# A change of order on VectorE and ScalarE at three places of a state-space and expert kernel

## The chip, the cores and the metric

The kernel runs on one core of a Trainium2 chip. The metric is the device time of one execution in microseconds (us); lower is better.

## The reference

The input x has 2 sequences of 2048 tokens with 256 features. Two layers follow each other, each added to x after a layer norm:

```python
x = x + layernorm(mamba_and_mlp(layernorm(x)))
x = x + layernorm(experts(layernorm(x)))
```

The first layer normalizes again, projects to z (512), xb, B (128 each), C (512) and dt (8 heads), and runs a recurrence over the tokens:

```python
state = state * exp(dt * A) + (dt * x_t) outer B_t     # per head, 64 x 64
y_t = state @ C_t
y = y + D * x_t;  y = rmsnorm(y * silu(z)) @ W_out
out = y + gelu(h @ fc1_w + fc1_b) @ fc2_w + fc2_b + residual
```

The second layer gives each token to 2 of 8 experts, chosen by a softmax over 8 logits. An expert is silu(x w1) * (x w2) times w3, 176 wide. A shared branch of the same form, 352 wide, is added for every token.

## The kernel before, in words

The 4096 tokens are 32 tiles of 128, in 8 blocks of 4. The program is written out by hand, with one instruction stream for each engine and semaphores between them. Each engine works strictly in the order in which its stream is written.

**First layer, one block after the other.** For block i, TensorE makes the projections of the normalized input. The wide ones are made as three matmuls of split operands (`three`, lines 496 to 498): the input hsT is cut by VectorE into an upper part (`split_made`, line 932) and the rest (`split_low`, line 938), and ScalarE copies the upper part (line 1413). Tile by tile, the narrow projections go through `xbd_of` (line 489) and VectorE's `take_xbd` (line 918). VectorE copies parts of C with `take_ct` (line 923), works out dt, and copies partsT (line 1058), from which TensorE broadcasts the decays (line 614). VectorE scans over these (line 1066). After it come the gelu branch and the four tiles of the recurrence. Each tile ends with an output projection on TensorE (`out_proj`) and two steps on VectorE:

- `finish_a(i, c)`, lines 975 to 978: the sum into the buffer o, and its statistics. GpSimd makes a scale of them (`finish`, lines 1648 and 1649).
- `finish_b(i, c)`, lines 983 to 985: o is shifted and scaled, added to x, and the statistics of x are taken. It reads the one buffer o, so it has to stand ahead of the next `finish_a`.

At the end of block i, VectorE's order is `take_xbd(i+1, 0)`, `finish_b(i, 2)`, `take_xbd(i+1, 1)`, the split of hsT with `low_y` (line 991) between its halves, and `take_ct(i+1, 0)`. Block i+1 begins with `take_xbd` 2 and 3 and two short steps of dt, then `finish_a(i, 3)` and `take_ct(i+1, 1)`.

**Routing.** TensorE does the shared branch in parts (`halves(q, m)`, then `down(q)`, line 732), while VectorE works out the routing. Between them stand four groups of 16 matmuls, `inverse(0)` to `inverse(3)` (line 750), whose result VectorE turns into the tables gidx and sidx (lines 1268 to 1276). TensorE's order at the end is `halves(3, 1)`, `halves(3, 2)`, `inverse(3)`, `down(3)`. `gate_sh(3, 2)` (line 1178) multiplies the last third of the shared branch, which `down(3)` needs. GpSimd gathers the tokens of an expert tile by gidx (line 1749) and scatters the results by sidx (line 1763). TensorE turns each gathered tile (line 756) and runs 71 expert tiles.

**Last stage.** Blocks 4 to 7 of the shared branch are made beside the last layer norm. VectorE's `mix(u)` (lines 1325 to 1339) adds the two experts' results and the shared branch for two tiles, 2u and 2u+1. ScalarE's `squares` (line 1604) sum the squares of tiles. GpSimd's `last_scales(g)` (lines 1774 to 1781) makes mean and scale of four tiles, once all four are squared. ScalarE's `norm_four(g)` (line 1598) scales them, VectorE's `last_adds(g)` (line 1347) adds them to x, and SyncE stores. The loads of a tile's data wait until the tile eight places earlier has been squared.

Of the kernel before, what the change touches and what calls it, by code (L numbers as in the profile page):

```python
# [23 lines left out]
CH = 4  # L24
# [52 lines left out]
def build(nc, x, w_in, w_out, fc1, fc2, w12, w3, cst, rows, sel, out):  # L77
# [10 lines left out]
    with ExitStack() as ctx:  # L88
# [116 lines left out]
        def x_of(t):  # L205

            return xa[:, t // CH % RING * CH + t % CH, :]
# [147 lines left out]
        def rows_of(m):  # L355
            return P if m < SM - 1 else SL
# [516 lines left out]
        def _(dve):  # L873
# [97 lines left out]
            def finish_a(i, c):  # L971

                t = i * CH + c
                dve.wait_ge(o_done, i * 4 + c + 1)
                dve.tensor_tensor(o[:], OB[c % 2][:, 0:DM], ub[:, c, :], ALU.add).then_inc(o_used, 1)
                dve.wait_ge(o_used, i * 4 + c + 1)
                ch.link(dve.bn_stats(st3[:], o[:]))
                dve.bn_aggr(mv3[:], st3[:]).then_inc(st3_ready, 1)  # L978

            def finish_b(i, c):  # L980
                t = i * CH + c
                dve.wait_ge(r3_ready, i * 4 + c + 1)
                ch.link(dve.tensor_scalar(o[:], o[:], mv3[:, 0:1], r3[:, 1:2], ALU.subtract, ALU.mult))
                ch.link(dve.tensor_tensor(x_of(t), x_of(t), o[:], ALU.add))
                dve.bn_stats(stf[:, c, :], x_of(t)).then_inc(x1_ready, 1)
                dve.wait_ge(x1_ready, t + 1)
# [13 lines left out]
            for i in range(NB):  # L1000
# [8 lines left out]
                if i == 0:  # L1009
                    dve.wait_ge(s_fc1, 16)  # L1010
                    split(*fc1_split[0], 3)
                if i > 0:
                    finish_a(i - 1, CH - 1)
                take_ct(i, 1)
                dve.wait_ge(e_ready, i + 1)
# [116 lines left out]
                    low(0)  # L1132
                if i < NB - 1:
                    take_xbd(i + 1, 0)
                finish_b(i, CH - 2)
                if i < NB - 1:
                    take_xbd(i + 1, 1)
                    dve.wait_ge(hst_ready, i * 2 + 4)
# [30 lines left out]
            def gate_sh(q, m):  # L1169

                dve.wait_ge(h2_done, 3 * q + m + 1)
                u = 3 * q + m
                if m < SM - 1:
                    dve.wait_ge(sil_ready, 2 * q + m + 1)
                if u >= 4:
                    dve.wait_ge(w3_done, 2 * ((u - 4) // 3 + 1))
                half = hs_sh[:, m, :] if m < SM - 1 else hs3[:, q, :]
                dve.tensor_tensor(he_sh[0:rows_of(m), u % 4, :], half, H2[m][0:rows_of(m), :], ALU.mult).then_inc(hes_ready, 1)
# [85 lines left out]
            one_hots(2)  # L1264
            one_hots(3)
            gate_sh(3, 1)
            dve.wait_ge(inv_done, 2 * NT // KT1)
            rc.mark(dve.tensor_scalar(dst[:, 0, :], I[:, 0:SJ], -2.0 * P, 2.0 * TOK, ALU.mult, ALU.add))
            rc.link(dve.tensor_scalar(dst[:, 1, :], I[:, 0:SJ], 0.0, None, ALU.is_equal))
# [4 lines left out]
            rc.link(dve.tensor_scalar(dst[:, 3, :], base[:], -1.0, None, ALU.add))  # L1274
            rc.link(dve.tensor_tensor(dst[:, 1, :], dst[:, 1, :], dst[:, 3, :], ALU.mult))
            dve.tensor_tensor(sidx[:], dst[:, 2, :], dst[:, 1, :], ALU.add).then_inc(sidx_ready, 1)
            gate_sh(3, 2)

            gj = grid.rearrange("p (j e) -> p j e", e=NE)
            link(dve.tensor_tensor(gj, ends.unsqueeze(1).broadcast_to([P, SJ, NE]),  # L1280
# [61 lines left out]
            def last_adds(g):  # L1342

                for s in range(g * CH, (g + 1) * CH):
                    t = late_tile(s)
                    dve.wait_ge(nrm_ready, s + 1)
                    dve.tensor_tensor(x1_of(t), x1_of(t), acc[:, s % AL, :], ALU.add).then_inc(out_ready, 1)
# [29 lines left out]
            last_adds(4)  # L1377
            mix(12)
            mix(13)
            last_adds(5)  # L1380
            mix(14)
            mix(15)
            last_adds(6)
            last_adds(7)
# [2 lines left out]
        def _(act):  # L1387
# [218 lines left out]
            def squares(*tiles):  # L1606

                for s in tiles:
                    square(s)
# [17 lines left out]
            norm_four(3)  # L1627
            squares(18, 19, 20, 21)
            silu_sh(7, 1)
            norm_four(4)  # L1630
            squares(22, 23)
            squares(24, 25)
            norm_four(5)
            squares(26, 27, 28, 29)
            norm_four(6)
            squares(30, 31)
            norm_four(7)

        @block.gpsimd
# [191 lines left out]
```

## Time and profile before

| | us |
|---|---|
| median of 3 runs | 918.26 |
| lowest and highest | 918.12, 919.94 |
| the profiled execution | 920.04 |
| its span, first to last instruction | 918.2 |

| engine | busy us | share of the span |
|---|---|---|
| TensorE, matmuls | 863.1 | 94% |
| VectorE | 632.1 | 69% |
| GpSimd | 544.6 | 59% |
| ScalarE | 418.6 | 46% |

The mean granted TensorE clock was 0.985 of full speed. The first layer takes about the first 580 us of the span, the routing goes on to 669, the expert tiles to 851, and the last stage to the end. A busy share is an average over all of them. The chain of waits is followed back from the last instruction, at each step to what released it, and so it says which engine sets the end in each stretch.

### The profile page before, as it was taken

The page shows a single profiled execution, that of the slowest core. Times are in us where ns is not written, and L with a number is a line of the kernel's source. Part 1 is how long each engine was busy: PE and PEld are TensorE (multiplying, and loading weights), DVE is VectorE, ACT ScalarE, POOL GpSimd, SP SyncE. Part 2 cuts the span into 40 slices and gives each one's busy share as a digit, 9 for nine tenths or more (in the row PEclk, how much of TensorE's full clock was granted, in tenths as well). Part 3 has the DMA queues.
Part 4 walks back from the last instruction along what each step waited for, and adds up shares of the span by engine and source line. Part 5 has one row for each costly group of instructions (what it writes and reads, how often), then busy time and mean ns, then how long its engine had stood idle before and what let it go on. Part 6 is the DMA issues. An engine that isn't in the chain of part 4 may idle for free.

```text
span 918.2 us, 14570 instructions
## 1 busy us (share of the span) xinstructions
PE 863.1 (94%) x4912; PEld 680.2 (74%) x4921; DVE 632.1 (69%) x1363; ACT 418.6 (46%) x837; POOL 544.6 (59%) x695
## 2 busy tenths in 40 slices
PE   3899999999999999999999999799889999999992
PEld 2669778778778778778778778678667777777781
DVE  4997977877877886886886886978713322333686
ACT  2753653553553553553553552562233333333364
POOL 2288298288288298298298278300157777776343
PEclk9999999999999999999999999899999999999997
DMA  8000100100100100100000032250533322233684
GB/s 266 1 1 1 47 1 1 46 1 1 47 1 1 47 1 1 47 1 1 1 1 1 1 123 64 80 145 24 177 104 104 103 101 102 101 103 98 237 269 153
DMA packets 40714, 59.74 MB, mean 65 GB/s; under 512 B 4631, under 2 KB 31095, under 8 KB 40399
## 3 DMA queue, kind: packets, MB, share of 16 engines
q1 hardware_dynamic: 31003, 36.18, 12.4%
q0 software_dynamic: 6816, 18.62, 6.1%
q10 hardware_dynamic: 2836, 4.18, 1.4%
q8 instruction: 34, 0.56, 0.2%
q14 instruction: 25, 0.20, 0.1%
HBM read 36.55 MB, written 22.41 MB: 64 GB/s over the span
## 4 chain that ended last, share of the span: by engine, by line
PE 65%; DVE 14%; POOL 5%; ACT 4%; issue 3%; DMA 2%; SPq 0%; ACTq 0%; DVEq 0%; POOLq 0%
PE W L783 9%; PE Y L645 6%; PE W L496 4%; PE W L498 4%; PE W L497 4%; PE O L823 3%; PE Y L823 3%; PE W L462 3%; PE I L627 3%; PE I L756 2%; PE X L634 2%; ACT acc L1598 2%; PE X L790 2%; PE W L672 2%; PE O L672 1%
## 5 line engine op out<-in xcount | busy, mean ns | idle before, releaser
L1749 POOL DMA_INDIRECT xl<-normed_x,gidx x71 | 70.0, 985 | 87.9 <-DVE gidx L1273 66.6
L783 PE MATMUL W<-w_s,he_sh 128*128 x284 | 96.0, 460 | 1.7 <-ACT he_sh L1571 1.7
L1066 DVE TENSOR_TENSOR_SCAN mid<-X,ident 128x512 f32<-128x512 f32 x64 | 77.6, 1221 | 19.5 <-PE X L614 17.6
L1763 POOL DMA_INDIRECT routed_y<-ob,sidx x71 | 70.3, 990 | 29.6 <-issue 18.6
L496 PE MATMUL W<-split_h,split_w 128*128 128x512 f32 x176 | 81.1, 461 | 4.9 <-ACT split_h L1413 4.1
L1489 ACT ACTIVATE ygn<-yg 128x512 f32<-128x512 f32 x32 | 20.2, 631 | 142.2 <-POOL yg L1734 142.2
L1290 DVE TENSOR_TENSOR he_sh<-he_sh,W 128x176 f32<-128x176 f32 x71 | 24.0, 338 | 86.7 <-ACT he_sh L1562 78.5
L1562 ACT ACTIVATE he_sh<-W 128x176 f32<-128x176 f32 x71 | 22.5, 317 | 112.4 <-PE W L783 112.4
L498 PE MATMUL W<-split_h,split_w 128*128 128x512 f32 x176 | 69.5, 395 | 0.0
L645 PEld LDWEIGHTS Y<-xdt,M 128*128 128x128 f32 x512 | 59.6, 191 | 13.4 <-issue 9.2
L783 PEld LDWEIGHTS W<-w_s,he_sh 128*128 128x128 f32 x284 | 53.6, 190 | 21.2 <-issue 2.4
L497 PE MATMUL W<-split_h,split_w 128*128 128x512 f32 x176 | 68.9, 391 | 0.0
L645 PE MATMUL Y<-xdt,M 128*128 128x128 f32 (+1 forms) x512 | 64.0, 278 | 0.8 <-DVE M L1080 0.8
L1708 POOL TENSOR_TENSOR g_lo<-mid,g_hi 128x512 fp32r<-128x512 f32 x48 | 61.2, 1305 | 2.4 <-ACT g_hi L1463 2.4
L1104 DVE TENSOR_TENSOR S<-S,X 64x256 f32<-64x256 f32 x64 | 26.7, 418 | 44.6 <-POOL S L1720 43.6
L1648 POOL TENSOR_SCALAR r<-mv 128x1 f32<-128x1 f32 x32 | 7.4, 233 | 68.5 <-DVE mv L978 67.2
L1655 POOL COPY nw<-mvb 128x4 f32<-128x4 f32 x8 | 1.5, 192 | 74.6 <-DVE mvb L883 74.6
L1460 ACT ACTIVATE mid<-W,cs 128x512 f32<-128x512 f32 x64 | 43.4, 678 | 3.2 <-PE W L498 2.5
L1730 POOL TENSOR_TENSOR dx<-t,dx 128x512 f32<-128x512 f32 x32 | 41.7, 1304 | 2.4 <-DVE t L1111 1.6
L1734 POOL TENSOR_TENSOR yg<-dx,sz 128x512 f32<-128x512 f32 x32 | 41.5, 1297 | 2.5
L496 PEld LDWEIGHTS W<-split_h,split_w 128*128 128x128 f32 x176 | 33.8, 192 | 10.4 <-issue 5.3
L1080 DVE TENSOR_TENSOR M<-W,mid 128x512 f32<-128x512 f32 x64 | 41.0, 682 | 0.6
(318 smaller groups left out, 2659.9 us busy)
## 6 DMA issues: line engine op xcount, KB each, us to landing
yl<-routed_y SPq DMA_DIRECT2D x32, 256.0 KB, 3.8
xa<-x SPq DMA_DIRECT2D x8, 512.0 KB, 3.9
w_s<-w SPq DMA_DIRECT2D x1, 2816.0 KB, 11.0
mixed_x<-xa SPq DMA_DIRECT2D x5, 512.0 KB, 2.9
xa_rest<-mixed_x SPq DMA_DIRECT2D x5, 512.0 KB, 6.2
out<-xa_rest SPq DMA_DIRECT2D x20, 128.0 KB, 3.4
normed_x<-v SPq DMA_DIRECT2D x4, 512.0 KB, 2.9
normed_x<-hs_sh SPq DMA_DIRECT2D x4, 512.0 KB, 2.8
```

Of the source, the lines that this page charges most:

```text
L496: pe.matmul(bk[:, :], a, b, start=(k == 0), stop=False)
L497: pe.matmul(bk[:, :], a_lo, b, start=False, stop=False)
L498: mm = pe.matmul(bk[:, :], a, b_lo, start=False, stop=(k == KD - 1))
L645: mm = pe.matmul(Y[:, lo * HD:(lo + n) * HD], M[:, c % 2, h, :], xdt[:, c % 2, lo * HD:(lo + n) * HD], start=True, stop=True)
L783: mm = pe.matmul(bk[:, 0:w], xT[:, k, :], w12_s[:, k, cols], start=(k == 0), stop=(k == KD - 1))
L823: mm = pe.matmul(YO[q % 2][:, 0:DM], heT[:, q % 2, k, :], w3_s[:, bass.ds(e * 2 + k, 1), :].rearrange("p s d -> p (s d)"), start=(k == 0), ...
L1066: dve.tensor_tensor_scan(L[:, h, :], X[(h + 1) % 2][:, :], ident4[:, :, :].rearrange("p c t -> p (c t)"), 0.0, ALU.mult, ALU.add).then_inc ...
L1460: act.activation(g32[:, f, :], W[(f + 2) % 3][:, :], ACT.Gelu_apprx_tanh, bias=f1b[:, f:f + 1]).then_inc(gelu_ready, 1)
L1708: pool.tensor_tensor(g_lo[:, f, :], g32[:, f, :], g_hi[:, f, :].bitcast(F32), ALU.subtract).then_inc(glo_ready, 1)
L1730: pc.link(pool.tensor_tensor(dx[:], t2[:], dx[:], ALU.add))
L1749: pool.indirect_dma_start(xl[:, n % XL, :], None, xn_dram, column(gidx, n)).then_inc(s_g[n % XL], 16)
L1763: pool.indirect_dma_start(yr_dram, column(sidx, n), ob[:, n % 4, :], None).then_inc(s_sc[n % 4], 16)
```

## The change

Three changes of order; no instruction is added or taken away.

- `finish_b(i, 2)` of blocks 0 to 6 stands in the next block's part, directly ahead of `finish_a(i, 3)`. In the last block it stays.
- `gate_sh(3, 2)` stands ahead of the wait for `inverse(3)`, no longer behind sidx.
- In the last stage VectorE does `mix(14)` ahead of `last_adds(5)`. ScalarE does `squares(22, 23)` ahead of `norm_four(4)`, and `squares(30, 31)` ahead of `norm_four(6)`.

```diff
@@ -1010,6 +1010,7 @@
                 if i > 0:
+                    finish_b(i - 1, CH - 2)
                     finish_a(i - 1, CH - 1)
                 take_ct(i, 1)
@@ -1132,7 +1133,8 @@
                 if i < NB - 1:
                     take_xbd(i + 1, 0)
-                finish_b(i, CH - 2)
+                else:
+                    finish_b(i, CH - 2)
                 if i < NB - 1:
                     take_xbd(i + 1, 1)
@@ -1264,6 +1266,7 @@
             gate_sh(3, 1)
+            gate_sh(3, 2)
             dve.wait_ge(inv_done, 2 * NT // KT1)
@@ -1274,7 +1277,6 @@
             dve.tensor_tensor(sidx[:], dst[:, 2, :], dst[:, 1, :], ALU.add).then_inc(sidx_ready, 1)
-            gate_sh(3, 2)
@@ -1377,8 +1379,8 @@
             mix(13)
+            mix(14)
             last_adds(5)
-            mix(14)
             mix(15)
@@ -1627,13 +1629,12 @@
             silu_sh(7, 1)
+            squares(22, 23)
             norm_four(4)
-            squares(22, 23)
             squares(24, 25)
             norm_four(5)
-            squares(26, 27, 28, 29)
+            squares(26, 27, 28, 29, 30, 31)
             norm_four(6)
-            squares(30, 31)
             norm_four(7)
```

## Rows read from the trace of the kernel before

**Rows 1.** The page's part 4: the chain that ended last, by engine.

```profile
PE 65%; DVE 14%; POOL 5%; ACT 4%; issue 3%; DMA 2%; SPq 0%; ACTq 0%; DVEq 0%; POOLq 0%
```

**Rows 2.** The chain, 158 to 184 us: start, us, what.

```profile
165.07 0.43 DVE xbd L918
...
168.40 1.07 ACT split_h L1413
...
182.11 0.43 DVE partsT L1058
182.62 0.59 PE W L496
```

**Rows 3.** Timeline of VectorE, 157 to 184 us: start, us, instruction, [idle before <-releaser].

```profile
158.02 1.11 DVE L983 TENSOR_SCALAR o<-o,mv,r 128x256 f32<-128x256 f32 x1
...
163.70 0.41 DVE L983 TENSOR_SCALAR o<-o,mv,r 128x256 f32<-128x256 f32 x1 [0.63 <-POOL r L1649]
...
170.92 0.18 DVE L978 BATCH_NORM_AGGREGATE mv<-st 128x2 f32<-128x6 f32 x1
171.27 0.69 DVE L923 COPY cT<-W 128x512 f32<-128x512 f32 x1 [0.16 <-PE W L498]
```

**Rows 4.** Timeline of TensorE, 155 to 186 us.

```profile
161.37 1.94 PE L489 MATMUL X<-win_s,hsT 128*128 128x264 f32 x8
...
169.60 0.47 PE L496 MATMUL W<-split_h,split_w 128*128 128x512 f32 x1 [0.57 <-ACT split_h L1413]
```

**Rows 5.** Timeline of GpSimd, 154 to 186 us.

```profile
171.19 0.19 POOL L1648 TENSOR_SCALAR r<-mv 128x1 f32<-128x1 f32 x1 [7.53 <-DVE mv L978]
```

**Rows 6.** Timeline of VectorE, 636 to 680 us.

```profile
659.72 0.23 DVE L1268 TENSOR_SCALAR one_j<-I 128x72 f32<-128x72 f32 x1 [1.71 <-PE I L750]
...
661.61 0.68 DVE L1178 TENSOR_TENSOR he_sh<-hs,X 96x512 f32<-96x512 f32 x1
```

**Rows 7.** Timeline of TensorE, 636 to 680 us.

```profile
662.34 4.55 PE L732 MATMUL O<-w_sh,he_sh 128*128 128x256 f32 x12 [2.66 <-DVE he_sh L1178]
666.72 2.76 PE L732 MATMUL Y<-w_sh,he_sh 128*128 128x256 f32 x12
669.32 0.38 PE L756 MATMUL I<-cs,xl 128*128 128x128 f32 x2
```

**Rows 8.** Busy time by stretch: us and busy of each engine, granted clock, DMA.

```profile
663.00:666.00 3.00, 3.00 (x8) 2.37 (x8) 1.21 (x4) 0.00 (x0) 2.39 (x3) 0.50 0.15 44
667.00:670.00 3.00, 2.71 (x14) 2.12 (x12) 0.00 (x0) 0.26 (x1) 2.39 (x3) 1.00 0.40 108
...
670.00:675.00 5.00, 3.61 (x13) 2.21 (x14) 0.68 (x2) 2.31 (x7) 3.17 (x4) 1.00 0.72 207
```

**Rows 9.** Timeline of GpSimd, 636 to 680 us: the first two gathers.

```profile
662.03 2.03 POOL L1749 DMA_INDIRECT xl<-normed_x,gidx  x1 [66.56 <-DVE gidx L1273]
664.37 0.95 POOL L1749 DMA_INDIRECT xl<-normed_x,gidx  x1 [0.30 <-issue]
```

**Rows 10.** Tile xl, 664.3 to 665.4 us: from issue to landing.

```profile
DMA to landing us min/median/max: 2.7/2.7/2.7
```

**Rows 11.** Timeline of VectorE, 846 to 918 us.

```profile
901.80 1.90 DVE L1347 TENSOR_TENSOR xa<-xa,acc 128x256 f32<-128x256 f32 x4 [1.18 <-ACT acc L1598]
903.62 0.87 DVE L1329 SCALAR_TENSOR_TENSOR acc<-yl,cw,O 128x256 f32<-128x256 f32 x2
...
905.36 0.86 DVE L1329 SCALAR_TENSOR_TENSOR acc<-yl,cw,Y 128x256 f32<-128x256 f32 x2
```

**Rows 12.** Timeline of ScalarE, 846 to 918 us.

```profile
901.17 2.07 ACT L1598 ACTIVATE acc<-acc,r 128x256 f32<-128x256 f32 x4 [1.73 <-POOL r L1781]
...
905.80 0.19 ACT L1604 ACTIVATION_READ_ACCUMULATOR yl<-acc 128x1 f32 x1
907.27 2.07 ACT L1598 ACTIVATE acc<-acc,r 128x256 f32<-128x256 f32 x4 [1.29 <-POOL r L1781]
...
913.15 2.07 ACT L1598 ACTIVATE acc<-acc,r 128x256 f32<-128x256 f32 x4 [3.01 <-POOL r L1781]
```

**Rows 13.** Timeline of GpSimd, 846 to 918 us: statistics of groups 5 and 7.

```profile
897.05 0.58 POOL L1774 TENSOR_SCALAR r<-sm 128x4 f32<-128x4 f32 x1 [2.99 <-ACT yl L1604]
...
910.22 0.19 POOL L1774 TENSOR_SCALAR r<-sm 128x4 f32<-128x4 f32 x1 [2.99 <-ACT yl L1604]
```

## The prediction

> **What bounds the kernel now.** I read the page first: the chain that ended last runs 65% through TensorE, 14% through VectorE, and smaller parts through GpSimd and ScalarE [rows 1]. So TensorE sets the end over most of the span, but the change touches no matmul. It can only pay where the chain leaves TensorE. I therefore looked at three places: the boundary between two blocks, the stretch in which the gather's indices are made, and the last 30 us.
>
> At a block boundary the chain of waits goes from VectorE's copy of tile 1's projections (165.07) over the split of the next block's input and ScalarE's rounding (168.40) to TensorE's first split matmul, and then back through VectorE until partsT is copied (182.11), which releases TensorE at 182.62 [rows 2]. VectorE has just one pause in it, 0.16 us ahead of the copy of cT, where TensorE is late [rows 3]. The reader is to see that VectorE sets the end of this stretch of 17.5 us, although TensorE is the busier engine. The same rows repeat at each of the seven boundaries, 69.4 us apart, with the same pauses to 0.05 us; I quote the second.
>
> **Part 1: the finish of tile 2 moves behind the next block's split.** Nothing is added or removed: three VectorE instructions (scale and shift, add to x, statistics) move, seven times. Where they stand now they begin at 163.70, after 0.63 us of waiting for GpSimd's scale, and the next instruction begins at 165.07 [rows 3]. So they cost 165.07 - 163.70 = 1.37 us of work plus 0.64 us of waiting.
>
> Taken away there, tile 1's copy waits only for its matmuls. The group of 8 projection matmuls begins at 161.37 and lasts 1.94 us, ends at 163.31 [rows 4]; signalling takes 0.1 us (partsT ends at 182.53, TensorE goes on at 182.62 [rows 2]). The copy begins at 163.4. From its old start to the end of tile 3's statistics VectorE ran without a pause: 170.92 + 0.19 - 165.07 = 6.04 us [rows 2, 3]. The moved work adds 1.37 us, since the GpSimd scale has then long been there. So cT's copy can begin at 163.4 + 6.04 + 1.37 = 170.8, against 171.27: **0.45 us** earlier. TensorE isn't later for it: the split begins 1.65 us earlier, ScalarE's rounding ends near 167.8, and TensorE, held now for 0.57 us by it [rows 4], goes on right behind the output projection, some 0.7 us earlier, near 168.9. Its first six split matmuls then end by 170.6 (1.67 us from 169.60 to 171.27), ahead of VectorE's 170.8.
>
> From there all of VectorE's chain to partsT is 0.45 us earlier, and TensorE with it. TensorE's 0.7 us are not gained: it now waits longer for partsT, about 0.3 us more. This is what is late next, and it is the reason why I count 0.45 and not 0.7. Seven boundaries: 7 x 0.45 = **3.1 us**. What waits on the moved steps: the transfer of x to memory wants tiles 0 to 3 of the block, and tile 3's finish comes later still, so it goes with the chain. The second finish_a rewrites the same buffer and stands behind, as before. Bounds: the same scale and shift took 1.11 us instead of 0.41 where GpSimd was at work (158.02 against 163.70 [rows 3]); at the new place GpSimd idles for 7.53 us up to 171.19 [rows 5], so I take the price without it. If half the gain is lost to such overlap the part gives 1.5 us; if TensorE's whole 0.7 us counts, 4.9 us.
>
> **Part 2: the last shared gate ahead of the indices.** Now VectorE pauses for 1.71 us until the last rank matmuls are done at 659.7, makes the indices in 9 instructions, and only then, at 661.61, the gate (0.68 us) [rows 6]. TensorE waits for it 2.66 us and runs the shared down projection from 662.34 to 669.32, where the first gathered tile is turned [rows 7]. In TensorE's order the gate's matmuls stand ahead of the last rank matmuls, so its 0.68 us fit into the 1.71 us pause and cost the indices nothing; that pause is the cover, without which the gather would be 0.6 us later. The down projection can then begin right behind the ranks, at 659.6.
>
> Its length is a second matter. Twelve of its matmuls take 4.55 us and the next twelve 2.76 us [rows 7]; the granted clock was 0.50 from 663 to 666 and 1.00 from 667 on [rows 8], so the first half ran at 1.2 GHz after the 2.66 us of idleness. Without that idleness both halves take 2.6 to 2.7 us: it ends at 659.6 + 5.2 = 664.8. Then the first gathered tile is late: its gather is issued at 662.03 and takes 2.03 us on GpSimd, and the one behind it, 0.95 us long, landed 2.7 us after its issue, so 1.75 us after its end [rows 9, 10]. The first lands at 662.03 + 2.03 + 1.75 = 665.8. TensorE turns it at 665.9 instead of 669.32: **3.4 us**. The expert loop behind it keeps its pace, since TensorE, VectorE and GpSimd's scatters all count from that tile and GpSimd's first gathers are ahead. 1.8 us of the 3.4 are the clock's (6.98 us now for what 5.2 do), so in an execution where the clock doesn't fall there, the gain is 1.6 us. Bounds 0.3 and 4.0 us.
>
> The first gather lasts 2.03 us while VectorE works. The Trainium skill (SBUF — State Buffer, section on the two separate sides) says that VectorE instructions that hold both ports keep GpSimd from writing its DMA descriptors. No row separates that from the cost of a first gather. By that rule, with VectorE finished 0.6 us earlier, the gather could land 0.6 us earlier and the sum would be 0.6 us lower.
>
> **Part 3: mix 14 ahead of the adds of group 5, and squares ahead of scalings.** VectorE pauses 1.18 us before the adds of group 5 (so mix 13 ends at 900.62), mixes from 903.62 to 905.36 (1.74 us) and starts mix 15 at 905.36 [rows 11]. In the new order mix 14 runs from 900.62 to 902.4, inside that pause, and the adds end at the 903.7 that they end at now, or earlier; mix 15 begins at 903.75, so **1.6 us** earlier. Mix 14's data: its loads were issued more than 6 us ahead, and its second operand is the down projection, which is over by then.
>
> The larger part is on ScalarE. The squares of mix 15 now stand behind the scaling of group 6 (907.27, 2.07 us), so GpSimd's last statistics begin at 910.22; the last scaling waits 3.01 us for them [rows 12, 13]. For mix 14, whose squares wait for nothing else, the second square was done at 905.80 + 0.19 = 905.99, so 2.37 us after the mix began [rows 11, 12]. For mix 15 that gives 903.75 + 2.37 = 906.1, and GpSimd's statistics begin at 906.2 instead of 910.22, 4.0 us earlier. ScalarE scales group 6 at 906.1 to 908.2 meanwhile, which is done before the statistics (2.93 us) end at 909.1. What this edit delays is that scaling of group 6, but it is still earlier than the group 7 that ends the kernel. I take off 0.2 us, as the statistics now lie beside VectorE's adds: **3.8 us**. The squares of tiles 22 and 23 ahead of the scaling of group 4 cost the adds of group 4 at most 0.45 us and give GpSimd its next statistics 2 us earlier, which shortens the pause of 1.73 us ahead of the scaling of group 5 [rows 12] and is no longer on the path. Bounds: if the statistics take 4.1 us as those of group 5 did (897.05 to 901.17 [rows 12, 13]), 2.8 us; nothing stretched, 4.0 us.
>
> **The sum.** The profiled execution took 920.04 us, its span 918.2. 920.04 - 3.1 - 3.4 - 3.8 = 909.7. The median of the runs shown is 918.26, 1.8 us less than the profiled execution, about what the low clock cost in part 2; against it I count part 2 at 1.6 us: 918.26 - 3.1 - 1.6 - 3.8 = 909.8. Both give **909.7 us**.
>
> **The rivals.**
> The low clock only moves. TensorE now has 1.1 us of idleness after the down projection and short waits between the first tiles; if the clock falls there, the start of the expert loop takes about 1.5 us longer: 911.2. For it: it fell after 2.66 us of idleness [rows 7, 8]. Against: it stayed at 1.00 over the present start of the expert loop, with TensorE busy 3.61 of 5 us [rows 8]. The Trainium skill (TensorE: Matmul & The Clock Gate, what is happening) has a low clock as the default and lets activity lift it, which would allow this.
> VectorE isn't the bound at the boundary. Then either TensorE's 0.7 us count in full (907.9) or another wait eats part 1 (912.8). For VectorE speaks that the chain runs through it without a pause.
> The tail doesn't follow: the loads of the last tiles or GpSimd's statistics come late, and part 3 gives nothing: 913.5. Against: only the last load is tight.
> Slower: the split doesn't start earlier, since something else than the moved work holds tile 1's copy at 165.07, and VectorE carries 1.37 us more ahead of partsT. Then cT's copy is at 172.5, 1.2 us later, 7 x 1.2 = 8.5 us, and the time is 909.7 + 3.1 + 8.5 = 921.3. It decides from a copy that begins later than 163.9, where part 1 gives nothing, to about 164.9, where it has eaten the other parts. The matmuls that it needs end at 163.31 [rows 4], so I give it little.
>
> **How the numbers follow.** Forecast 0.58; low clock moved 0.13; TensorE's 0.7 us in full 0.07; part 1 nothing 0.07; the gather earlier (the port rule, 909.1) 0.04; tail without gain 0.07; slower 0.04. A measurement can tell about 0.2%, 1.8 us, from no change, so faster is below 916.4. Only the slower rival ends above 920; two failures at once would reach the middle. Faster 0.94, same 0.02, slower 0.04. The range for 8 in 10 takes in both values of TensorE's gain, the moved clock and part 1 without gain: 907.4 to 912.8.
>
> **What would show it.** Right: VectorE goes from tile 1's copy at once into the split, TensorE's pause of 0.57 us ahead of the split matmuls is gone, one of about 0.5 us stands ahead of the matmul that reads partsT, and the blocks are 68.95 us apart. The down projection follows the rank matmuls without a gap, at full clock, and the first turn comes about 6.3 us after they end. The last statistics begin 2.5 us after the start of mix 15, where it is 910.22 - 905.36 = 4.9 us now. Wrong: blocks 69.4 us apart or more, a low clock behind the down projection, or a last scaling that still waits for squares behind another scaling.

## The result, and the profile after

The median after is **906.57 us** (4 runs, 906.08 to 906.90), beside 918.19 for before (4 runs, 915.13 to 919.94): the ratio estimated from the runs is 0.9866, with a 95% interval of 0.9835 to 0.9896 (the quotient of the two medians is 0.9873). The change is faster, as forecast, and by more: 11.6 us by the medians where 8.5 were forecast, and 0.8 us below the low end of the range. The profiled execution took 906.74 us, its span 904.9, against 920.04 and 918.2.

Because the order of instructions hardly changes, the same milestones can be read in both timelines. Here is where the 13.3 us between the two profiled executions lie:

| stretch | before | after | gain | forecast |
|---|---|---|---|---|
| start to the first boundary's partsT | 112.69 | 111.02 | 1.7 | 0.45 |
| from there to the seventh boundary's partsT | 415.21 | 411.27 | 3.9 | 2.7 |
| from there to the start of `inverse(3)` | 130.62 | 130.53 | 0.1 | 0 |
| `inverse(3)` to the first gathered tile's turn | 10.80 | 6.86 | 3.9 | 3.4 |
| first turn to the last stage's first split matmul | 182.12 | 182.07 | 0.05 | 0 |
| from there to the last scaling's start | 61.71 | 58.13 | 3.6 | 3.8 |
| sum | | | 13.3 | 10.3 |

The second row holds six distances between blocks. Five of them are 69.4 us in before and 68.74 in after; the last, which the prediction took to be 69.4 too, is 68.22 and 67.59. The mean difference is 0.66 us.

Of the 1.7 us in the first row 0.7 are the first boundary's. The other 1.0 lies in block 0, which the change doesn't touch. VectorE in before, then in after:

```profile
53.88 1.44 DVE L1070 TENSOR_TENSOR fc_r<-fc_w,fc_r 128x256 fp32r<-128x256 f32 x1
```

```profile
54.03 0.39 DVE L1071 TENSOR_TENSOR fc_r<-fc_w,fc_r 128x256 fp32r<-128x256 f32 x1
```

And TensorE in before:

```profile
58.02 2.00 PE L645 MATMUL Y<-xdt,M 128*128 128x128 f32 x16 [0.77 <-DVE M L1080]
```

The same matmuls begin at 57.21 in after, without a wait. From 42.6 to 54 us TensorE is level in the two executions, to 0.05 us. One of the eight fc_r steps (a weight that VectorE prepares in block 0) is long in nearly every execution (1.28 us at 45.77 in after, where VectorE still has time to spare); in before it comes so late that M is late. Three executions with part 1 (eid_early, no_squares and no_mix, below) have the same wait of 0.77 us, so this 1.0 us is a matter of the execution and not of the change. Why the step is long stays open.

**The boundary.** The timeline of VectorE in the changed kernel, at the boundary that [rows 2 to 4] show; all of it is about 1.7 us earlier here, 1.0 from block 0 and 0.66 from the boundary before:

```profile
161.60 0.43 DVE L918 COPY xbd<-X 128x264 f32<-128x264 f32 x1 [0.29 <-PE X L489]
161.95 1.21 DVE L932 TENSOR_TENSOR M<-hsT,high 128x1024 int32<-128x1024 int32 x1
...
166.55 0.41 DVE L983 TENSOR_SCALAR o<-o,mv,r 128x256 f32<-128x256 f32 x1
...
168.83 0.18 DVE L978 BATCH_NORM_AGGREGATE mv<-st 128x2 f32<-128x6 f32 x1
168.93 0.66 DVE L923 COPY cT<-W 128x512 f32<-128x512 f32 x1
...
179.72 0.42 DVE L1059 COPY partsT<-X 24x508 bf16<-24x508 bf16 x1
```

Tile 1's copy waits for its matmuls alone. The moved scale and shift takes 0.41 us at its new place, and cT's copy follows without the pause of 0.16 us [rows 3]. The one pause that TensorE has in the same stretch, from its timeline:

```profile
180.20 0.39 PE L614 MATMUL X<-partsT,sel_b 128*128 128x512 bf16 x1 [0.52 <-DVE partsT L1059]
```

TensorE's waits over the whole span, from the list of waits (us in total, times, longest), first the one of before, then that of the changed kernel:

```profile
PE W L496 <- ACT split_h L1413: 4.1, 7, 0.6
```

```profile
PE X L614 <- DVE partsT L1059: 3.1, 6, 0.5
```

The pause of 0.57 us ahead of the split matmuls [rows 4], 4.1 us over seven boundaries in before, has no row left. In its place stands one of 0.52 us at partsT, at six boundaries. The seventh, which the prediction took to be like the others, has none: TensorE comes to that matmul at 524.00, 1.3 us after partsT's copy has ended (522.29 and 0.42). So there VectorE doesn't set the end at partsT, and what sets the 0.63 us of that boundary isn't worked out.

**The routing.** TensorE's timeline in the changed kernel:

```profile
652.82 1.16 PE L750 MATMUL I<-val_j,one_s 128*128 128x144 bf16 x16 [0.60 <-ACT val_j L1544]
653.82 2.81 PE L732 MATMUL O<-w_sh,he_sh 128*128 128x256 f32 x12
656.47 2.76 PE L732 MATMUL Y<-w_sh,he_sh 128*128 128x256 f32 x12
659.68 0.41 PE L756 MATMUL I<-cs,xl 128*128 128x128 f32 x2 [0.46 <-DMA xl<-normed_x,gidx]
```

VectorE's timeline there, the gate and the first step of the indices:

```profile
652.26 0.68 DVE L1180 TENSOR_TENSOR he_sh<-hs,X 96x512 f32<-96x512 f32 x1
654.02 0.23 DVE L1271 TENSOR_SCALAR one_j<-I 128x72 f32<-128x72 f32 x1 [1.08 <-PE I L750]
```

GpSimd's timeline there, the first two gathers:

```profile
656.32 1.45 POOL L1750 DMA_INDIRECT xl<-normed_x,gidx  x1 [66.53 <-DVE gidx L1276]
658.07 0.95 POOL L1750 DMA_INDIRECT xl<-normed_x,gidx  x1 [0.30 <-issue]
```

The gate lies in VectorE's pause (1.08 us left of 1.71 [rows 6]). The down projection follows the rank matmuls without a gap and takes 2.81 and 2.76 us, against 4.55 and 2.76 [rows 7]; the 0.46 us ahead of the first turn are its wait for the gather. The first gather took 1.45 us, not 2.03 [rows 9]. Busy time by stretch (length, then busy us of each engine, then the granted clock) shows the clock at full speed during the down projection, where [rows 8] had 0.50, and behind it:

```profile
654.00:657.00 3.00, 3.00 (x15) 2.62 (x15) 2.67 (x12) 0.00 (x0) 0.68 (x1) 1.00 0.00 0
657.00:660.00 3.00, 2.54 (x13) 1.80 (x11) 0.98 (x3) 0.00 (x0) 2.39 (x3) 1.00 0.23 63
660.00:665.00 5.00, 3.42 (x13) 1.92 (x12) 0.60 (x2) 2.56 (x7) 3.78 (x5) 1.00 0.70 209
```

**The tail.** VectorE's timeline in the changed kernel, mix 14, the adds of group 5 and mix 15, beside [rows 11]:

```profile
891.08 0.87 DVE L1331 SCALAR_TENSOR_TENSOR acc<-yl,cw,O 128x256 f32<-128x256 f32 x2
...
892.80 1.42 DVE L1349 TENSOR_TENSOR xa<-xa,acc 128x256 f32<-128x256 f32 x4
894.14 0.86 DVE L1331 SCALAR_TENSOR_TENSOR acc<-yl,cw,Y 128x256 f32<-128x256 f32 x2
```

ScalarE's timeline there, the last three scalings, beside [rows 12]:

```profile
889.88 2.06 ACT L1600 ACTIVATE acc<-acc,r 128x256 f32<-128x256 f32 x4
...
896.38 2.06 ACT L1600 ACTIVATE acc<-acc,r 128x256 f32<-128x256 f32 x4
899.88 2.07 ACT L1600 ACTIVATE acc<-acc,r 128x256 f32<-128x256 f32 x4 [1.44 <-POOL r L1782]
```

GpSimd's timeline there, the last statistics, beside [rows 13]:

```profile
896.56 0.19 POOL L1775 TENSOR_SCALAR r<-sm 128x4 f32<-128x4 f32 x1 [0.29 <-ACT yl L1606]
```

The last statistics begin 896.56 - 894.14 = 2.4 us after the start of mix 15 (4.9 before, 2.5 forecast), and the last scaling waits 1.44 us instead of 3.01. The pauses ahead of the adds and of the scaling of group 5 are gone.

The page's part 4 for after, beside [rows 1]:

```profile
PE 71%; DVE 20%; POOL 3%; issue 2%; DMA 2%; ACT 2%; ACTq 0%; POOLq 0%; DVEq 0%; SPq 0%
```

VectorE's share of the chain rose from 14% to 20%, although its stretches at the boundaries got shorter. The chain counts who released whom: TensorE is now held at partsT, at the end of VectorE's run through the boundary. That row names the next thing to move.

### The profile page after: what moved, and what is told of

Read it like the earlier page. It is cut to its first block, busy times and chain, and to the rows that moved or that the text cites. A ratio compares the mean times of both kernels' runs of the same rounds, so it can differ in the third digit from the quotient of the medians.

```text
span 904.9 us, 14578 instructions
## 1 busy us (share of the span) xinstructions
PE 859.3 (95%) x4920; PEld 678.7 (75%) x4921; DVE 630.1 (70%) x1363; ACT 418.3 (46%) x837; POOL 544.1 (60%) x695
## 4 chain that ended last, share of the span: by engine, by line
PE 71%; DVE 20%; POOL 3%; issue 2%; DMA 2%; ACT 2%; ACTq 0%; POOLq 0%; DVEq 0%; SPq 0%
PE W L783 9%; PE Y L645 6%; PE W L496 4%; PE W L498 4%; PE W L497 4%; PE O L823 3%; PE Y L823 3%; PE W L462 3%; PE I L627 3%; PE I L756 2%; PE X L489 2%; PE X L634 2%; PE X L790 2%; PE W L672 2%; PE X L614 2%
## 5 line engine op out<-in xcount | busy, mean ns | idle before, releaser
L1465 ACT ACTIVATE g_hi<-mid 128x512 fp32r<-128x512 f32 x64 | 40.5, 633 | 2.0
```

## The experiments

Times are medians with the lowest and highest in brackets, ratios are to the kernel before on the same chip, with the 95% interval. The kernel before had medians of 917.7 to 918.3 in all of these comparisons.

### Each part alone

**part1** keeps only the first edit of the diff above (two hunks), **part2** only the gate's line, **part3** only the tail's three moves; the rest is the kernel before.

> Only part 1 (the finish of tile 2 behind the split), on the kernel before. Theory, part 1 was sized too small: blocks 68.75 us apart instead of 69.4, so 7 x 0.66 = 4.6 us less than the kernel before. The prediction's own term: 3.1 us. Rival, the surplus over the forecast is chance in the runs of the kernel before and part 1 is what was forecast: 3.1 us, blocks 68.95 apart. The pause of TensorE ahead of the matmul that reads partsT is 0.5 us in all of them.

> Only part 2 (the last shared gate ahead of the indices), on the kernel before. Theory: in the profile the time from the last rank matmuls' start to the first turn of a gathered tile goes from 10.8 to 6.9 us, 3.9 us less; in the runs less than that, 2.0 to 2.5 us, if the low clock of the down projection is not in every run of the kernel before, and 3.9 if it is. The prediction's term: 3.4 in the profile, 1.6 without the low clock.

> Only part 3 (the last stage), on the kernel before. Theory and prediction agree: 3.8 to 4.0 us less, the last statistics begin 2.5 us after mix 15 begins. Rival, the tail's gain depends on the other parts' shift of the loads: under 3 us.

| kernel | us | ratio |
|---|---|---|
| part1 | 915.35 (911.86 to 917.82) | 0.9973 (0.9960 to 0.9986) |
| part2 | 915.03 (913.54 to 916.03) | 0.9963 (0.9950 to 0.9976) |
| part3 | 914.39 (911.56 to 915.31) | 0.9962 (0.9947 to 0.9976) |

Means say it more finely: before 918.1, then 915.1, 915.0 and 914.1, so gains of 3.1, 3.2 and 4.0 us (from the unrounded means), 10.2 together. Each part pays by itself, and to within the scatter they add up to the whole, 11 us by the means (below). In the timelines part1's blocks are 68.74 us apart, as in the changed kernel. Part 2 shortens the way from `inverse(3)` to the first turn to 6.91 us. Part 3 shortens the way from the last stage's first split matmul to the last scaling from 61.71 to 57.93.

Two of these kernels say something that they were not made for. TensorE in part1, from its timeline, has the pause of before and not its slow matmuls:

```profile
655.68 2.86 PE L732 MATMUL O<-w_sh,he_sh 128*128 128x256 f32 x12 [2.66 <-DVE he_sh L1180]
658.38 2.76 PE L732 MATMUL Y<-w_sh,he_sh 128*128 128x256 f32 x12
```

Its way from `inverse(3)` to the first turn is 9.12 us, and part3's 9.11, where before had 10.80. So 1.7 us of before's 10.80 come with the low clock and not in every execution, and the part that is always there fell from 9.1 to 6.9, by 2.2 us instead of the 1.6 that I counted. Part 2's 3.2 us in timed runs leave 1.0 for the clock, a little over half of its 1.7. The surplus is the first gather: 2.04 us in part1 and part3, 1.45 in part2.

### The changed kernel without part 1, and part 1 once more

**no_part1** is the changed kernel with the first edit undone; **no_part1_again**, **part1_again** and **changed_again** repeat kernels in one comparison, and **changed** repeats the changed kernel in another.

> The changed kernel without part 1 (the finish of tile 2 stands where it stood). The pause that draws the low clock into the down projection is gone in it and in the changed kernel alike, so the difference to the changed kernel (906.6) is part 1 by itself. Theory, part 1 is worth what the distance of the blocks says (68.74 against 69.40): 7 x 0.66 = 4.6 us, so 911.2. Rival, what the runs of part 1 alone gave: 2.5 to 3 us, 909.3. The forecast's term, 3.1 us, gives 909.7.

> The changed kernel again, beside the kernel before on one chip, for the size of the whole: 11.4 us less (906.6), and for a second look at how much one execution differs from another. By the profiles looked at so far, the time from the start to the block boundaries differs by up to 2.7 us between executions of the same instructions, with the low clock near 37 us.

> The changed kernel once more, on the same chip as the next two. 906.6 to 907.4 by the runs so far.

> The changed kernel without part 1. If part 1 is worth what the blocks' distance says, 4.6 us more than changed_again; if what the runs said so far, 3.1 to 3.4 us more. In the latter case the profile should show where over 1 us is given back outside the boundaries, as in a stage behind the first layer that is longer with part 1.

> Part 1 alone again, beside the kernel before. 4.6 us less by the blocks' distance, 3.1 us by the runs so far.

| kernel | us | ratio |
|---|---|---|
| no_part1 | 910.06 (909.35 to 912.37) | 0.9909 (0.9895 to 0.9923) |
| changed | 907.65 (905.72 to 908.68) | 0.9889 (0.9871 to 0.9906) |
| changed_again | 907.35 (906.33 to 907.56) | 0.9882 (0.9866 to 0.9898) |
| no_part1_again | 910.93 (909.87 to 912.36) | 0.9924 (0.9910 to 0.9938) |
| part1_again | 915.09 (913.95 to 916.00) | 0.9971 (0.9960 to 0.9983) |

By the means, taking part 1 away from the changed kernel costs 911.0 - 907.1 = 3.9 us in one comparison; adding it to the kernel before gives 3.1 and 2.5 us. By the timelines the start of `inverse(3)`, which has all seven boundaries before it, lies at 651.9 to 654.7 us in ten profiled executions with part 1 (mean 653.1; fin3 and both, below, left out) and at 655.4 to 658.5 in six without (657.4): 4.3 us. So part 1 is worth 2.5 to 4.3 us. Seven boundaries of 0.66 us, much the same in every timeline, would give 4.6. Whether some of that is lost elsewhere or only drowned in the scatter of the executions, these runs don't settle.

part1_again also shows the clock. It has the same instructions as part1 and the same pause, and in its profiled execution the clock fell. Its timeline of TensorE:

```profile
656.49 4.42 PE L732 MATMUL O<-w_sh,he_sh 128*128 128x256 f32 x12 [2.66 <-DVE he_sh L1180]
```

And its busy time by stretch, with the granted clock third from the end:

```profile
658.00:661.00 3.00, 3.00 (x8) 2.37 (x8) 0.42 (x3) 0.00 (x0) 2.10 (x3) 0.50 0.30 87
```

The changed kernels repeat at 907.65 and 907.35, a little above the first 906.57. Over the twelve runs the changed kernel has a mean of 907.0, and before, over all its runs, 918.0 or so: the gain is 11 us.

### The pause ahead of the down projection, filled

**filled** is the kernel before with ten matmuls, whose result nothing reads, in the pause of 2.66 us. It takes the idleness away and leaves the order.

```diff
             inverse(3)
+            pe.wait_ge(sil_ready, 7)
+            for u in range(10):
+                pe.matmul(W[0][:, :], wsh[:, 0, u % KD, 0:P], fr[7][:, 0, u % KD, :], start=True, stop=True)
             down(3)
```

> The kernel before, with ten matmuls of one row block (their result is not used) in TensorE's pause ahead of the last down projection. Theory, the pause brings on the low clock in some executions and not in others (1 of the 3 profiled with the pause), at 1.8 us each time: the down projection takes 5.6 us or less in the profile, and the median is 0.5 to 1 us below the kernel before. Rival, the low clock there is the rule and one profile in three is chance of the other sort: 1.5 to 1.8 us below it. Or the clock there has no part in the median: no difference.

It took 916.41 us (914.83 to 917.72), ratio 0.9981 (0.9972 to 0.9990): 1.5 us by the medians, 1.8 by the means. The down projection ran at full clock (2.86 and 2.76 us), and `inverse(3)` to first turn took 9.13 us. The low clock's whole price there was 1.7 us. A kernel without it gains nearly all of that in the mean (the interval allows 0.9 to 2.6 us), while part 2 above left a little over half of it. So the timed runs of before have the low clock in about half of the executions at the least, and of the five profiled executions with this pause three have it (before, part1_again and gate_beside, below; not part1 and part3). My sum against the median had it in none.

### The tail's edits apart

**no_squares** is the changed kernel with ScalarE's old order; **no_mix** is the changed kernel with VectorE's old order.

```diff
-            squares(22, 23)
             norm_four(4)
+            squares(22, 23)
...
-            squares(26, 27, 28, 29, 30, 31)
+            squares(26, 27, 28, 29)
             norm_four(6)
+            squares(30, 31)
```

```diff
-            mix(14)
             last_adds(5)
+            mix(14)
```

> The changed kernel with ScalarE's order of the last stage as before; VectorE's mix 14 stays ahead. The prediction's split of part 3 (1.6 us from VectorE, 2.3 us from ScalarE) gives 906.6 + 2.3 = 908.9. Rival, mix 15 comes earlier but its squares still wait behind the scaling of group 6, which itself waits for squares behind the scaling of group 5: the mix alone is worth nothing, 906.6 + 3.9 = 910.5.

> The changed kernel with VectorE's order of the last stage as before (mix 14 behind the adds of group 5); ScalarE's squares stay ahead. The prediction's split gives 906.6 + 1.6 = 908.2. Rival, with squares 22 and 23 ahead the scaling of group 5 is done 2 us earlier, the adds of group 5 wait for nothing, and mix 14 before or behind them makes no difference: 906.6.

| kernel | us | ratio | first split matmul to last scaling |
|---|---|---|---|
| before | 918.29 | 1 | 61.71 |
| no_squares | 911.54 (909.89 to 912.59) | 0.9922 (0.9907 to 0.9938) | 61.78 |
| no_mix | 908.34 (906.96 to 908.60) | 0.9889 (0.9874 to 0.9903) | 57.96 |
| the changed kernel (other comparisons) | 906.57 to 907.65 | 0.9866 to 0.9889 | 57.9 to 58.1 |

By the last column VectorE's move alone gives nothing and ScalarE's two moves give all of it; which of the two gives how much was not taken apart. The timelines say why. In no_squares VectorE begins mix 15 early, and ScalarE doesn't take it up. Its timeline of VectorE:

```profile
894.58 1.44 DVE L1349 TENSOR_TENSOR xa<-xa,acc 128x256 f32<-128x256 f32 x4
895.93 0.87 DVE L1331 SCALAR_TENSOR_TENSOR acc<-yl,cw,Y 128x256 f32<-128x256 f32 x2
```

And its timeline of ScalarE, the scaling of group 6, the squares of mix 15 behind it, and the last scaling:

```profile
899.54 2.08 ACT L1600 ACTIVATE acc<-acc,r 128x256 f32<-128x256 f32 x4 [2.38 <-POOL r L1783]
901.52 0.40 ACT L1606 ACTIVATE yl<-acc 128x256 f32<-128x256 f32 x1
...
905.41 2.07 ACT L1600 ACTIVATE acc<-acc,r 128x256 f32<-128x256 f32 x4 [3.00 <-POOL r L1783]
```

Mix 15 begins at 895.93 and its squares at 901.52, because they stand behind group 6's scaling, and that waits for statistics. In no_mix it is the other way round, as its timeline of VectorE shows:

```profile
892.59 1.42 DVE L1349 TENSOR_TENSOR xa<-xa,acc 128x256 f32<-128x256 f32 x4
893.93 0.86 DVE L1331 SCALAR_TENSOR_TENSOR acc<-yl,cw,O 128x256 f32<-128x256 f32 x2
...
895.65 0.87 DVE L1331 SCALAR_TENSOR_TENSOR acc<-yl,cw,Y 128x256 f32<-128x256 f32 x2
```

The adds of group 5 wait for nothing, since the squares of tiles 22 and 23 ahead of group 4's scaling brought the scaling of group 5 forward. Without a pause it doesn't matter on which side of the adds mix 14 stands: from the end of mix 13 to mix 15 it is 895.65 - 892.59 = 3.06 us here, and 894.14 - 891.08 = 3.06 in the changed kernel. By its median no_mix is 0.7 to 1.8 us above the changed kernel and would fit the 908.2 of my division. In its profiled execution this isn't in the tail: it lost 1.8 us before the first boundary's partsT (112.85 against 111.02), where the clock was low for 6.8 us from 37.2 on, against 3.4 us in after's, and TensorE waited 0.77 us for M. Whether its other four executions were long for the same reason isn't shown.

### The next wait: the finish of tile 3

**fin3** is the changed kernel with what the row at partsT suggests. The second half of tile 3's finish goes behind partsT's copy, and the reset of S and the second layer's statistics behind the first two scans.

```diff
-                if i > 0:
-                    finish_b(i - 1, CH - 1)
                 dve.wait_ge(ln_ready, i + 1)
...
                 dve.tensor_copy(partsT[0:3 * NH, :, 1:P], ptv[:, :, 1:P]).then_inc(pt_ready, 1)
-                dve.tensor_tensor(S[:] ..., keep ..., ALU.bitwise_and).then_inc(s_reset, 1)
-                second_stats(i)
+                if i > 0:
+                    finish_b(i - 1, CH - 1)
                 for h in range(NH):
+                    if h == 2:
+                        dve.tensor_tensor(S[:] ..., keep ..., ALU.bitwise_and).then_inc(s_reset, 1)
+                        second_stats(i)
```

> The changed kernel, with the finish of tile 3 (1.37 us on VectorE) also moved, from ahead of partsT to behind it, and the reset of S and the second statistics behind the first two scans. Theory, TensorE waits 0.5 us for partsT at each boundary since VectorE is the bound there: partsT comes 1.37 us earlier, TensorE's pause is gone, 7 x 0.5 = 3.5 us less, 903.1, and no more, since TensorE is then the bound. Rival, the time lost at partsT is given back in the scans, which start late by the moved work: within 1 us of 906.6.

It took **902.55 us** (901.03 to 903.33), ratio 0.9827 (0.9811 to 0.9842): 4.5 us below the changed kernel's mean of 907.0 over all its runs, and the best time, together with that of the kernel **both** below. Blocks are 67.92 us apart (68.74 in after), so 7 x 0.82 = 5.7 us by the distance, and again somewhat less by the times. Both are more than the 3.5 us that I had expected from a pause of 0.5. VectorE at the same boundary, from its timeline:

```profile
179.85 0.42 DVE L1057 COPY partsT<-X 24x508 bf16<-24x508 bf16 x1
180.20 0.39 DVE L983 TENSOR_SCALAR o<-o,mv,r 128x256 f32<-128x256 f32 x1
...
181.54 1.22 DVE L1068 TENSOR_TENSOR_SCAN mid<-X,ident 128x512 f32<-128x512 f32 x1
182.92 1.22 DVE L1068 TENSOR_TENSOR_SCAN mid<-X,ident 128x512 f32<-128x512 f32 x1 [0.15 <-PE X L614]
184.06 0.66 DVE L1063 TENSOR_TENSOR S<-S,keep 128x512 int32<-128x512 int32 x1
```

From the start of the split to partsT VectorE needs 16.41 us instead of 17.77. TensorE's first matmul on partsT waits no longer. At the next boundary it stood 0.51 us idle before it in the changed kernel (248.95); here it begins at 248.79, 0.16 us before the row ahead of it ends. So such a pause is worth itself and the overlap, 0.67 of the 0.82 us. The scans catch up with TensorE's pace (one broadcast every 1.63 us, one scan 1.22), which leaves room for the moved steps. The chain that ended last, from the page of fin3, runs through TensorE almost alone:

```profile
PE 83%; DVE 4%; POOL 2%; DMA 2%; issue 1%; ACT 1%; ACTq 0%; POOLq 0%; SPq 0%; DVEq 0%
```

### The first gather and VectorE's work beside it

**eid_early** is the changed kernel with the expert numbers (the five instructions behind sidx, lines 1282 to 1287 of the changed kernel, 2.1 us) ahead of the first one-hots, so that VectorE stands still beside the gather. **both** is fin3 with the same move. **beside** is eid_early with two more of those 0.75 us instructions right behind sidx, whose result is not used. **gate_beside** is eid_early with the gate back behind sidx. The edit of eid_early, then those that beside and gate_beside add to it:

```diff
+            (the five steps from gj to eid)
             gate_sh(1, 1)
...
             dve.tensor_tensor(sidx[:], ...).then_inc(sidx_ready, 1)
-            (the five steps from gj to eid)
```

```diff
             dve.tensor_tensor(sidx[:], ...).then_inc(sidx_ready, 1)
+            for u in range(2):
+                link(dve.tensor_tensor(gj, ends ..., iota ..., ALU.is_le))
```

```diff
-            gate_sh(3, 2)
             dve.wait_ge(inv_done, 2 * NT // KT1)
...
             dve.tensor_tensor(sidx[:], ...).then_inc(sidx_ready, 1)
+            gate_sh(3, 2)
```

> The changed kernel, with the five VectorE instructions of the expert numbers (eid) made before the first one-hots and not beside the first gather. Theory, VectorE's work lengthens the first gather (2.03 us beside 2.3 us of it in the kernel before, 1.45 us beside 1.8 us in the changed one): the gather takes 0.95 us like the others, lands 0.5 us earlier, TensorE's pause of 0.46 us ahead of the first turn is gone, and the time is 0.4 us lower. Rival, the first gather is long since it is the first: it stays at 1.4 us or more and the time stays within 0.2 us.

> The changed kernel with both further moves: the finish of tile 3 behind partsT, and the expert numbers made early. If they add up: 902.55 (the first alone) less 0.2 to 0.3, 902.3. If the early expert numbers delay the one-hots: 902.6 or more.

> The changed kernel with the expert numbers made early, and two added VectorE instructions of 0.75 us each (the comparison of ends and iota, result not used) right behind sidx, so beside the first gather. Theory, the gather stands still while VectorE runs such an instruction: it takes 1.2 + 1.2 to 1.5 = 2.4 to 2.7 us. Rival, the gather is lengthened by being the first and by when it starts: 1.2 us, whatever VectorE does.

> The changed kernel with the expert numbers made early and the last shared gate back behind sidx, so that VectorE does only the gate beside the first gather. If the gate (0.68 us, it reads PSUM) is what lengthens the gather: 1.8 us or more instead of 1.23. If not: 1.2 to 1.45 us, and it takes the gate and the expert numbers together, or a start right behind them.

| kernel | VectorE beside the first gather | first gather, us | kernel, us |
|---|---|---|---|
| before | gate and expert numbers | 2.03 | 918.19 |
| after | expert numbers | 1.45 | 906.57 |
| eid_early | nothing | 1.23 | 906.26 (905.62 to 908.44) |
| beside | 1.5 us of the expert numbers' first step | 1.44 | 906.02, one run |
| gate_beside | last 0.3 us of the gate | 1.23 | 912.33, one run |

eid_early's ratio is 0.9880 (0.9858 to 0.9902), and **both** took 902.55 (901.40 to 902.86), ratio 0.9831 (0.9817 to 0.9844), the same as fin3. So the gather's length depends on what VectorE does, and next to nothing is to be had there: from `inverse(3)` to the first turn it is 6.65 us in eid_early's timeline and 6.86 in after's, and a gain of 0.2 us doesn't show in the timed runs. I had expected the gather to fall to the 0.95 us of its successors; it fell to 1.23. The theory that GpSimd stands still for as long as VectorE's instructions last fell with beside. Its timeline of GpSimd:

```profile
655.42 1.44 POOL L1754 DMA_INDIRECT xl<-normed_x,gidx  x1 [66.07 <-DVE gidx L1284]
```

And of VectorE, the two added instructions:

```profile
655.01 1.54 DVE L1289 TENSOR_TENSOR one_s<-tl,cs 128x576 f32<-128x576 f32 x2
```

1.1 us of that work lie beside the gather and lengthen it by 0.21 us. The gate's last 0.3 us alone lengthen it by nothing. What makes 2.03 us of it, when gate and expert numbers follow each other, stays open.

gate_beside was slow for another reason. With the gate behind sidx the pause of TensorE is back, and in this one execution the clock was low for 6.8 us from 656.5 on. Its first gather, from GpSimd's timeline:

```profile
656.67 1.23 POOL L1751 DMA_INDIRECT xl<-normed_x,gidx  x1 [67.12 <-DVE gidx L1283]
```

The down projection took 5.49 and 3.27 us, and `inverse(3)` to first turn 12.22 us, 5.4 more than in after, which is its whole distance to the changed kernel (912.33 against 907.0). Against the 9.1 us of part1, which has the same pause at full clock, 3.1 of them are the clock's.

## Why the prediction was right in kind and short in size

The measured median lies 3.1 us below the forecast of 909.7 and 0.8 below the range. The step that failed most is in the sum against the median: part 2 was counted at 1.6 us, and alone it gave 3.2 by the means. In the sum against the profiled execution part 1 was short by 1.5 us and the first gather by 0.6, and 1.0 us of block 0 stood in no sum. Here they are one by one.

**Part 1, the mechanism: right.** VectorE sets the end of the boundary, the moved work fits where it was put, TensorE's pause of 0.57 us went, and one of 0.52 us stands at partsT, where about 0.5 was forecast. The rival that TensorE's whole 0.7 us count is refuted by that row, and fin3 shows it from the other side: only when VectorE's run to partsT is shortened too does TensorE gain the rest. The slower rival, that something else holds tile 1's copy, is refuted by its row (161.60, released by TensorE).

**Part 1, the size: too small.** The step "cT's copy can begin at 163.4 + 6.04 + 1.37 = 170.8, against 171.27: 0.45 us" was mis-sized. From the copy's start to the end of tile 3's statistics it is 168.83 + 0.18 - 161.60 = 7.41 us in after, exactly the 6.04 + 1.37 of the sum. But a copy that waits for nobody starts before the row of its predecessor ends: cT's begins at 168.93, where that row ends at 169.01. The sum counted to the end of the row. With a tile 1 copy 0.05 us earlier than summed this makes 0.59 us at cT, 0.64 at partsT, and 0.66 in the distance of the blocks. Over seven boundaries that is 4.6 us instead of 3.1 in the timelines; in timed runs part 1 gave 2.5 to 3.9, and 3.1 lies within that. So this term fell short in the profiled execution, and not surely in the median.

**Part 2, the mechanism: right.** The gate cost the indices nothing, the down projection ran at once and at full clock, and the first turn waits for the gather. The rival that the low clock only moves is refuted by the stretches above: 1.00 behind the down projection, and none of the twelve profiled executions with the gate moved has a low clock there. The pause there was 0.46 us, not 1.1, since the gather landed earlier.

**Part 2, the size: too small, and for the median wrongly argued.** Two steps failed. The first gather was taken at its old 2.03 us and took 1.45, worth 0.6 us; the rival that gave it 0.6 us less had a chance of 0.04. That rival was built on the Trainium skill (SBUF — State Buffer, the section on the two separate sides). That section has GpSimd blocked for the whole of a VectorE instruction in a two-port mode, or of one with two inputs in SBUF if GpSimd's operation reads SBUF. The runs agree in so far as the gather is shorter when VectorE works less beside it; a full standstill they don't show (1.1 us of VectorE's work beside it cost 0.21), and in which mode those instructions ran no run shows. The other step is "The median of the runs shown is 918.26, 1.8 us less than the profiled execution, about what the low clock cost in part 2; against it I count part 2 at 1.6 us". Part 2 alone gave 3.2 us in timed runs, by the means, and filled 1.5 to 1.8: the low clock belongs to half or more of the executions of before, so its price stands in the timed runs too, for the most part.

**The agreement of the two sums was chance.** 909.7 and 909.8 looked like two readings that confirm each other. In fact the profiled execution of before was some 2 us above the mean for reasons that the change doesn't touch. One shows below the table: 1.0 us of block 0, of which 0.77 are TensorE's wait for M. It isn't the length of the low clock near 38 us: both executions have 3.4 us of it, and TensorE is level behind it, at 42.6. I had a difference of 1.8 us and one cause of that size at hand, and took one for the other. With the whole 3.4 us in it the sum against the median would have been 918.26 - 3.1 - 3.4 - 3.8 = 908.0, or 907.4 with the gather, and the mean of the twelve runs is 907.0.

**Part 3: the sum right, its division wrong.** 3.8 us were forecast; the timelines give 3.6 to 3.8, part3 in timed runs 4.0. The step that gave "1.6 us" to VectorE's move and the rest to ScalarE's failed. Each alone would have to be followed to the last scaling: VectorE's gain stops at a ScalarE that is still behind group 6's scaling, and ScalarE's move takes the pause away in which VectorE's was to hide. By the timelines the three edits are worth 3.6 to 3.8 together, ScalarE's two alone 3.75, VectorE's alone nothing. I had seen half of that, where I wrote that squares 22 and 23 shorten the pause ahead of the scaling of group 5, and called it off the path.

**The range.** 907.4 to 912.8 leaned to the losses, with four rivals above the forecast and two below by at most 1.8 us. The misses all went the other way: gather 0.6, low clock in the timed runs 1.0 to 1.8.

## What to carry to other kernels

When work is moved off an engine's run, follow the run to the place where the bound engine takes it up again: what is late there caps the gain, and is the next thing to move (the 0.52 us at six of seven boundaries became 4.5 us in fin3). When two edits in one stage are each costed by the wait they remove, ask whether the first removes the second's wait; here, by the timelines, one of them was worth nothing. And a profiled execution that differs from the median by about the size of a cause that you know is no evidence for that cause: the executions of one kernel here spread over several us.

## What the runs showed of the hardware

- The same pause of TensorE, 2.66 us, was followed by half clock in the profiled executions of before (0.50, down projection 4.55 and 2.76 us) and part1_again (4.42 and 2.92), and by full clock in part1 and part3 (2.86 us for the first half). In gate_beside the low clock lasted 6.8 us. The Trainium skill (TensorE: Matmul & The Clock Gate, what is actually happening) ties the high clock to activity and says that the window in which activity is measured runs on by itself, so that one kernel differs from run to run. Equal pauses with different ends agree with that; no run here tests it. The mean price here was 1.0 us by part2 and 1.8 by filled.
- Equal instruction streams scatter by nearly as much as each of these edits is worth, or more. Start to the first boundary's partsT lay between 110.0 and 112.9 us over ten profiled executions with part 1. Two things go with it: a low clock of 0, 3.4 or 6.8 us near 37 to 40 us (none in the two shortest, 6.8 in the longest), and TensorE's wait for M in block 0, 0.77 us in the three longest (111.63, 112.17, 112.85) and 0 to 0.43 in the others. The 25 runs of before in one comparison lay between 915.6 and 921.6, with a mean granted clock of 0.991 in the shortest and 0.984 in the two longest.
- The first indirect gather of a run took 1.23 us with VectorE still, or beside the last 0.3 us of the gate alone, and 1.44 to 2.04 with more of VectorE's work beside it, its successors 0.95. Its length isn't in proportion to the busy time beside it: 1.1 us of work cost 0.21, some 2 us cost 0.8.
